# Edge stage of a graph network kernel: the one-hot of destination nodes made from a broadcast load instead of a transposition

## What was changed

`dst` of a group (512 int32) is loaded from DRAM to all 128 partitions, a broadcast of 2 KB to each. VectorE compares it with one number per partition, the window base plus the partition's index (`dst_key`), and writes the one-hot with nodes on partitions and edges along the free axis, the form in which the matmul takes it. The one-hot with edges on partitions, the four transpositions and the copy by ScalarE are gone, as is the PSUM bank that they used. SyncE issues the new load between those of the features and the window, with two buffers.

```diff
-        t.dst_rel = sb("dst_rel", [P, pl.EC], BF16)
+        t.dst_key = sb("dst_key", [P, pl.EG])
...
-                v.tensor_tensor(t.dst_rel[:, :].rearrange("p (g j) -> p g j", j=J),
-                                dst_f[:, :].rearrange("p (g j) -> p g j", j=J),
-                                over(base_ps, J), ALU.subtract)
+                v.tensor_scalar(t.dst_key[:, :], base_ps, t.less_p[:, 0:1], None, ALU.subtract)
...
-        dst_hot = sb("dst_hot", [P, R, J * P], BF16)
+        dst_all = sb("dst_all", [P, 2, GROUP], I32)
         dst_hot_t = sb("dst_hot_t", [P, 2, J * P], BF16)
...
             def _(sp):
+                def load_dst(i, u):
+                    wait_back(sp, dst_hot_ready, i, u, 2)
+                    if isinstance(i, int) and i * R + u >= pl.WHOLE:
+                        sp.dma_start(dst_all[:, u % 2, 0:pl.REST], t.dst[pl.WHOLE * GROUP:pl.E]
+                                     .partition_broadcast(P)).then_inc(dst_loaded[u], 16)
+                    else:
+                        sp.dma_start(dst_all[:, u % 2, :], t.dst[ds((i * R + u) * GROUP, GROUP)]
+                                     .partition_broadcast(P)).then_inc(dst_loaded[u], 16)
...
                             if near:
+                                load_dst(i, u)
                                 load_window(i, u)
...
-                def turned_hot(i, u):
-                    act.wait_ge(dst_hot_turned[u], i + 1)
-                    wait_back(act, multiplied, i, u, 2)
-                    nc.scalar.copy(dst_hot_t[:, u % 2, :], hot_ps).then_inc(dst_hot_copied[u], 1)
...
-                        staggered(act, N_IT, [(0, turned_feat), (0, turned_hot), (1, to_rows)])
+                        staggered(act, N_IT, [(0, turned_feat), (1, to_rows)])
...
-                def turn_hot(i, u):
-                    pe.wait_ge(dst_hot_ready[u], i + 1)
-                    wait_back(pe, dst_hot_copied, i, u, 1)
-                    for j in range(J):
-                        last = nc.tensor.transpose(hot_ps[:, j * P:(j + 1) * P],
-                                                   dst_hot[:, u, j * P:(j + 1) * P], t.ident_bf[:, :])
-                    last.then_inc(dst_hot_turned[u], 1)
...
-                        pe.wait_ge(dst_hot_copied[u], i + 1)
+                        pe.wait_ge(dst_hot_ready[u], i + 1)
...
                 def one_hot(i, u):
-                    wait_used(dve, dst_hot_turned[u], i)
-                    v.tensor_tensor(dst_hot[:, u, :].rearrange("p (j n) -> p j n", j=J),
-                                    over(t.dst_rel[:, ds((i * R + u) * J, J)], P),
-                                    under(t.lane_bf[:, :], J), ALU.is_equal).then_inc(dst_hot_ready[u], 1)
+                    dve.wait_ge(dst_loaded[u], i * 16 + 16)
+                    wait_back(dve, multiplied, i, u, 2)
+                    v.tensor_scalar(dst_hot_t[:, u % 2, :].rearrange("p (j n) -> p j n", j=J),
+                                    dst_all[:, u % 2, :].rearrange("p (n j) -> p j n", j=J),
+                                    t.dst_key[:, ds(i * R + u, 1)], None,
+                                    ALU.is_equal).then_inc(dst_hot_ready[u], 1)
```

More of the change, by code:

```diff
@@ L655, in edges @@
             sems, ("feat_loaded", "feat_turned", "feat_t_ready", "product_ready"))
-        window_loaded, dst_hot_ready, dst_hot_turned, dst_hot_copied = map(
-            sems, ("window_loaded", "dst_hot_ready", "dst_hot_turned", "dst_hot_t_ready"))
+        window_loaded, dst_loaded, dst_hot_ready = map(
+            sems, ("window_loaded", "dst_loaded", "dst_hot_t_ready"))
         gathered, dst_ready, ranked, picked, place_sum, place_ready, ids_ready = map(
@@ L668, in edges @@
         rank_ps = t.psum[:, 6, 0:JN + NT]
-        hot_ps = t.psum[:, 7, 0:J * P // 2].bitcast(BF16)
         C = -(-pl.SU // P)
@@ L748, in program @@
                         if near:
+                            load_dst(N_IT - 1, u)
                             load_window(N_IT - 1, u)
@@ L911, in program @@
                 def program(near):
-                    steps = [(0, turn_feat)] + [(0, turn_hot)] * near
-                    steps += [(1, lambda i, u: product(i, u, near)), (0, rank_edges)]
-                    staggered(pe, N_IT, steps)
+                    staggered(pe, N_IT, [(0, turn_feat), (1, lambda i, u: product(i, u, near)),
+                                         (0, rank_edges)])
                 by_kind(pe, program)
```

## The program it belongs to

```python
h = relu(layernorm(x))
ni, nj = h[src], h[dst]
hidden = leaky_relu(ni @ ni_w.T + ni_b + nj @ nj_w.T + nj_b + edge @ e_w.T + e_b)
logit = einsum("ehd,hd->eh", hidden, attn)            # 8 heads of 16
score = softmax of logit over the edges with one src
msg = (concat([nj, edge]) @ msg_w.T + msg_b) * score
out = x + segment_sum(msg, src) @ out_w.T + out_b
```

## Where the time went without the edit

| | |
|---|---|
| median of 3 runs | 2035.88 us (2029.2 to 2039.63) |
| profiled execution, its own time | 2038.41 us |
| its span | 2036.6 us |
| scatters of the edge stage, first and last start | 167.6 and 1212.4 us |
| busy in 400 to 1000 us: PE, DVE, ACT, POOL | 585.25, 439.89, 239.65, 461.87 us |
| granted TensorE clock, DMA share there | 1.00, 0.56 |

### One profiled run, no edit

One profiled execution on the slowest core, in us unless ns is written; L12 is line 12 of the kernel. 1 busy time (PEld: TensorE's weight loads), 2 busy tenths in 40 slices (PEclk: granted clock), 3 DMA queues, 4 the chain that ended last, 5 costly groups with the idle time before them and its releaser, 6 DMA issues. The chain is left out here.

```text
span 2036.6 us, 53306 instructions
## 1 busy us (share of the span) xinstructions
PE 1748.0 (86%) x13363; PEld 1341.7 (66%) x13364; DVE 1510.7 (74%) x3883; ACT 818.4 (40%) x1429; POOL 1169.5 (57%) x1711
## 2 busy tenths in 40 slices
PE   0768999999999999999999768888889836888886
PEld 0326777777776766767667547777778735777776
DVE  3647777777777777776777546888888886888887
ACT  0243444444334433443343226676666721222222
POOL 0005777777777777777777752222222205777775
PEclk9998999999999999999999988999999977999999
DMA  4125555655555555555555736666666628777773
GB/s 100 41 88 162 182 187 187 187 187 182 180 188 178 185 185 177 187 176 184 185 177 186 135 120 151 155 153 154 155 153 153 154 56 218 188 192 189 189 192 94
DMA packets 358308, 330.63 MB, mean 162 GB/s; under 512 B 36074, under 2 KB 304684, under 8 KB 358274
## 3 DMA queue, kind: packets, MB, share of 16 engines
q1 hardware_dynamic: 257526, 186.40, 35.6%
q0 software_dynamic: 37632, 112.05, 15.0%
q10 hardware_dynamic: 63116, 31.79, 6.1%
HBM read 208.06 MB, written 122.44 MB: 162 GB/s over the span
## 5 line engine op out<-in xcount | busy, mean ns | idle before, releaser
L790 POOL DMA_INDIRECT sorted_rows<-rows,place x784 | 798.7, 1019 | 258.4 <-issue 196.1
L901 PE MATMUL psum<-w_edge,feat_t 128*128 128x256 f32 x1568 | 481.5, 389 | 0.0
L842 ACT COPY rows<-psum 128x1024 f32<-128x1024 f32 x196 | 198.4, 1012 | 500.2 <-PE psum L907 358.6
L907 PE MATMUL psum<-windows,dst_hot_t 128*128 128x256 bf16 x2352 | 398.2, 277 | 0.0
L1507 PE MATMUL psum<-wm,one_s 128*128 128x136 f32 x1792 | 268.2, 294 | 64.1 <-DVE one_s L1525 34.9
L907 PEld LDWEIGHTS psum<-windows,dst_hot_t 128*128 128x128 bf16 x2352 | 228.2, 97 | 130.2 <-issue 2.8
L1492 POOL TENSOR_TENSOR wm<-msg,wm 128x512 f32<-128x512 f32 x224 | 235.8, 1058 | 121.8 <-ACT wm L1470 63.4
L1507 PEld LDWEIGHTS psum<-wm,one_s 128*128 128x128 f32 x1792 | 225.0, 192 | 107.1 <-issue 103.5
L901 PEld LDWEIGHTS psum<-w_edge,feat_t 128*128 128x128 f32 x1568 | 240.0, 191 | 11.3
L1166 POOL TENSOR_TENSOR rel_bf<-half,tile_base 128x4 bf16<-128x4 f32 x224 | 44.7, 200 | 317.5 <-DMA half<-sorted_rows 317.5
L1135 PE MATMUL psum<-nodes,one_t 128*128 x1792 | 221.5, 220 | 0.0
(11 more groups left out here) (178 smaller groups left out, 2906.2 us busy)
## 6 DMA issues: line engine op xcount, KB each, us to landing
half<-sorted_rows SPq DMA_DIRECT2D x448, 140.0 KB, 2.7
feat<-in_edge_attr SPq DMA_DIRECT2D x195, 256.0 KB, 2.8
msg<-sorted_rows ACTq DMA_DIRECT2D x224, 128.0 KB, 3.3
msg<-sorted_rows SPq DMA_DIRECT2D x224, 128.0 KB, 3.5
windows<-dst_table SPq DMA_DIRECT2D x196, 128.0 KB, 2.1
sorted_rows<-rows,place POOLq DMA_INDIRECT x784
dst_table<-bm_out SPq DMA_DIRECT2D x50, 128.0 KB, 1.7
out<-node_a SPq DMA_DIRECT2D x12, 256.0 KB
```

Source lines behind the costliest of these rows:

```text
L790: nc.gpsimd.indirect_dma_start(out=t.rows[:, :], out_offset=bass.IndirectOffsetOnAxis(ap=place[:, u, j:j + 1], axis=0), in_=rows[:, u, j * ...
L842: nc.scalar.copy(rows_view(u), prod_view(u)).then_inc(rows_ready[u], 1)
L901: last = nc.tensor.matmul(to, feat_t[:, u % 2, j * P:(j + 1) * P], t.w_edge[:, :], start=True, stop=not near)
L907: last = nc.tensor.matmul(to, dst_hot_t[:, u % 2, j * P:(j + 1) * P], part, start=False, stop=k == 2)
```

## Forecast, written ahead of the run

GpSimd's scatters were taken to bound the edge stage, 196 x 4 x 1.32 us = 1035 us unchanged; with a few us for the start and about 0.5 us less in the tables, it predicted 2036 us, range 2012 to 2062.

## Measured

New time over old: 1.0157, so slower.

The kernel got slower: 2066.8 us in the median of 4 runs (2064.4 to 2068.3) against 2034.7 us (2029.2 to 2039.6) in four runs of the kernel before, a ratio of 1.0157 with a 95% interval of 1.0129 to 1.0186. The span of the profiled execution grew from 2036.6 to 2062.7 us, and the edge stage accounts for it: first to last scatter took 1212.4 - 167.6 = 1044.8 us before and 1242.8 - 166.9 = 1075.9 us after.

What follows compares the result with a forecast made beforehand.

Steps and rivals of the forecast that it cites:

- the work taken away is worth nothing: Edge stage: four transpositions off TensorE and a 591 ns copy off ScalarE per group save nothing; 1035 us of scatters stays.
- the load is absorbed: Edge stage, DMA: 256 KB more per group, a share near 0.18 on top of 0.56, absorbed by scatter buffers of four groups.
- the excess of 47 ns per scatter: GpSimd's scatters: mean time above the usual 0.97 us, 37 us in 784 scatters, the only thing that can move.
- GpSimd sets the pace and is never starved: Edge stage: four scatters of 1.32 us fill the 5.28 us period; gaps stay 0.30 us, TensorE only keeps pace.
- The start, for which a few us were allowed: Start of the edge stage: it waits for one more load, costing a few us.
- One comparison is exchanged for another of the same size: VectorE, per group: a 694 ns comparison gives way to one of the same size reading int32 with a stride.
- The way to slower: GpSimd's scatters: busier DMA or a disturbing comparison adds 40 ns each, 31 us, giving 2067 us; slower by over 0.5%: 0.32.

## Review

### Why the prediction was right and where it failed

The main cause of the loss is that the scatters on GpSimd got longer, from 1019 to 1068 ns on the mean, 38.3 us over 784 of them, because more of them ran into an operation of VectorE on operands in SBUF. The step of the prediction that failed is the one that put the effect on the scatters at nothing: it held that the work taken away is worth nothing because none of it is GpSimd's, that the load is absorbed, and so that the excess of 47 ns per scatter stays; the excess grew by 49 ns. A scatter that starts while such an operation runs takes longer by what is left of it less some 0.125 us, up to half a microsecond in the kernel before; a reduction over the rows and an addition with one operand in PSUM, which in the changed kernel ran at 73 and 41 scatter starts, held none. 185 scatters were longer than 1.00 us before and 309 after; all 784 together had 38.3 us above 0.97 us each before and 76.5 us after. With only one tile of VectorE moved from SBUF to PSUM in the changed kernel, so that one of these operations had a single SBUF operand, 2066.8 us became 2044.4 us; with two more of these operations left out as well, 2016.1 us, at the same DMA loads and the same number of matmuls. The Trainium skill, "SBUF — State Buffer", section "SBUF: two separate sides", states that VectorE and GpSimd exclude each other on a shared port pair when VectorE's operation runs in a 2-port perf mode or, against an operation of GpSimd that reads SBUF, has two SBUF inputs, and that GpSimd cannot write the descriptors of its DMAs during a 2-port perf-mode operation. The trace agrees for operations with two SBUF inputs: of 81 scatters that started under the product of rank and one-hot (with which VectorE finds an edge's place in the order) 79 were long, the other two starting when 0.13 us or less of it was left, and with rank in PSUM none of 112.

- "GpSimd sets the pace and is never starved": right over most of the stage, also after. Its idle time before a scatter stayed at 251.5 us / 784 = 0.32 us. The start, for which a few us were allowed, did not move: the first scatter came at 166.9 instead of 167.6 us.
- "The work taken off TensorE and ScalarE is worth nothing, as none of it is GpSimd's": wrong. With the transposition and the copy alone left out of the kernel before, it took 2019.5 us, 14.6 us less. GpSimd's queue didn't wait for that work, but with it VectorE's sequence went on 2.70 us in the median after the last scatter of four groups earlier, and without it 1.73 us (400 to 1000 us), and fewer of VectorE's operations lay over a scatter's start: 163 scatters were long instead of 185, and for less time, 25.7 instead of 36.4 us.
- "One comparison is exchanged for another of the same size": the size was right, 701 against 694 ns, and did not matter. Against the kernel with the old comparison and neither transposition nor load (2019.5 us), the one with the new comparison and its waits, still without the load, took 2049.2 us: 29.7 us more. The new comparison holds a scatter not only at its start: where it came in 0.19 to 0.46 us later, the scatter ended 0.12 us after it (all 35 in that range), which the old one never did (0 of 46 in the same range). It also has two buffers where the old one had four. How the 29.7 us divide between form, waits and timing was not settled, and stays open.
- "The load of 256 KB per group is absorbed by the buffers of four groups": no engine ran dry, but it was not absorbed. It took 15 points of the DMA engines where 18 were forecast. Taking only the load out of the changed kernel gave back 17.6 us (2049.2 us), and adding only the load to the kernel before cost 10.3 us (2045.1 us). It does not slow the scatters as such: the fastest kernel of all, the changed one with rank in PSUM and without the two splits of the window, 2016.1 us, carried it too. It delays their landing (the last packet of a group's scatters ended 2.4 instead of 1.4 us in the median after the last scatter instruction), and with that the start of VectorE's sequence, from 2.24 to 3.30 us in the median after the last scatter of four groups earlier (400 to 1000 us).
- "The excess of 47 ns per scatter is the only thing that can move": right in the main, 38.3 us of scatters against 6.9 us of waits. The way to slower was put at 40 ns and 2067 us; 49 ns and 2066.8 us were measured. The closeness of the time is luck: nothing had set the 40 ns, and the 38.3 us that 49 ns make were brought down by those 6.9 us less waiting at the ends of the stage. The prediction took this for the less likely case and named a disturbing comparison or busier DMA engines as possible causes, but didn't look for the cause of the excess, although the trace of the kernel before had it: a scatter of 1.37 us there started while the comparison ran. So the predicted 2036 us and the range up to 2062 us missed.

One path from the kernel before to the changed one goes over 14.6 us gained by leaving out transposition and copy, 29.7 us lost by the new comparison with its waits, and 17.6 us lost by the load, together 32.7 us where 32.1 us were measured. The sum must come out, as each step starts from the kernel in which the last one ended, and the 0.6 us lie between two measurements of the kernel before; it is no proof that each part keeps its size elsewhere. They all act through the timing of VectorE against GpSimd, and in the kernel before the load cost 10.3 us instead of 17.6 us.

### What to carry to other kernels

Where GpSimd issues indirect DMAs without a pause, lay its timeline beside VectorE's: a scatter that is longer than the shortest is likely held by an operation of VectorE over its start. Putting one operand of that operation into PSUM took the hold away here (22.4 us for one tile); taking work off an engine that "only keeps pace", or adding a load that "is absorbed", can move the holds either way, here by 10 to 18 us. So the fixed cost of the engine that sets the pace is worth explaining down to its last 5% before it is called fixed.

### What the runs showed that was not expected

- The hold has a sharp start. In the kernel before, the product of rank and one-hot (L955) held all 21 scatters that started 0.05 to 0.2 us after it, and none of the 17 that started less than 0.05 us after it or up to 0.1 us before it. Where the two began within 0.05 us of each other (12 times), it was VectorE's operation that took longer, 529 to 593 ns against 511 to 537 ns otherwise:

```profile
374.52 0.59 DVE L955 TENSOR_TENSOR shared<-shared 128x200 f32<-128x200 f32 x1
374.55 0.97 POOL L790 DMA_INDIRECT sorted_rows<-rows,place  x1 [0.30 <-issue]
```

The Trainium skill, "SBUF — State Buffer", section "SBUF: two separate sides", states that whichever of the two starts first has the port pair for its whole instruction and the other is blocked. The trace agrees that either can block the other. It doesn't agree on the whole instruction for the scatter: one of 0.97 us delayed this operation by less than 0.1 us, and where the operation began later in a scatter, by nothing; there the measurement decides.

- The scatters that the new comparison held at their end were over 0.12 us after the comparison. The Trainium skill, "SBUF — State Buffer", section "A bandwidth-pool intuition that's wrong (but worth ruling out)", gives about 115 ns after the end of VectorE's operation for a DMA of GpSimd that waited; the trace agrees.
- A comparison of int32 with a number per partition took 701 ns for 512 elements, and the same with a broadcast second tensor 1086 ns.
- Were the scatters' starts spread at random over the group of 5.26 us, how much would the four operations of 0.70, 0.42, 0.45 and 0.52 us cost? Each holds a scatter that starts at least 0.05 us after it, for what is left less 0.125 us. That makes the sum of the squares of their lengths less 0.175 us over twice the period, 0.53 / 10.5 = 0.05 us per scatter or some 40 us in 784 (an estimate from these rows). The kernel before had 38.3 us and the changed one 76.5 us, of which 6.2 us were holds at a scatter's end: the kernel before lay near chance, and it is the changed one whose timing was unfavourable. With the transposition and the copy left out of the kernel before, 27.5 us were left, better than chance.
